# Moving the weight splits and the gated sums between the engines of a two-phase expert kernel

## The chip, the cores and the metric

The kernel runs on one Trainium2 chip, on all 8 of its cores at once. Each core works on one of the eight sequences, the weights are given to every core, and the cores do not talk to each other. The metric is the device time of the slowest core, in microseconds (us).

## The reference

Eight sequences of 256 tokens with 128 features pass through three residual steps. Everything is float32.

```
x = x + 0.5 * ffn(layernorm(x))
x = x + retrieve(layernorm(x))
x = x + 0.5 * ffn(layernorm(x))

ffn(x):   q, k, v = x@Wq+bq, x@Wk+bk, x@Wv+bv
          x = x + softmax(q k^T / sqrt(128)) v @ Wo + bo
          gates = softmax(x@Wg + bg)                  # 8 experts
          hmid  = relu(x @ W1[e] + b1[e])             # 128 -> 512
          eout  = hmid @ W2[e] + b2[e]                # 512 -> 128
          return x + sum over e of gates[e] * eout[e]
retrieve: ((x*q_scale)(x*k_scale)^T * decay^(s-t-1) for s > t) @ x * out_scale
```

Every expert is applied to every token, and both `ffn` steps use the same weights.

## The kernel before

A core holds its 256 tokens with the features on the partitions. The program has two **phases**, `k` = 0 and 1, one for each `ffn`, with the retrieval between them. A phase is an attention part and an **expert stage**.

The expert stage computes in pairs of hidden tiles: 8 experts, 4 tiles of 128 hidden units each, two tiles to a **pair** `p`, so 16 pairs, and expert `e` has pairs 2e and 2e+1. Every float32 factor is split into a high half in the float32r type and a low half, which is the factor less its high half, and a product is three matmuls: low weight by high input, high by high, high weight by low input. For a pair the engines do this:

- TensorE: `up(p)`, 6 matmuls of 256 columns into a bank of `up_ps`, and four pairs later (`LAG`) `down(p)`, 6 matmuls into `down_ps[e % 4]`. In a step of its loop `up(p)` is followed by `down(p - 4)`.
- ScalarE: `relu(p)`, two activations from `up_ps` into `hF`.
- ScalarE or VectorE: `hi(p)`, the cast of `hF` into `hhi`. Before the change ScalarE does it for the pairs in `HI_ON_ACT`, VectorE for the other ten.
- VectorE: `lo(p)`, `hF` less `hhi` into `hlo`.
- The last pair is cut into halves (`end_hi`, `end_lo`).

When an expert's two pairs are through, VectorE multiplies its sum by its gate (`gate`, at the pairs in `GATE_AT`) and GpSimd adds the product to `facc` (`add`). `finish` treats the last expert. `down` of expert e+4 may overwrite a bank when expert e's gate has read it.

The gates are 8 rows of 256. They go out to a tensor in HBM, `gate_rows`, and come back to all partitions in two DMAs of four experts each, `gbc`. SyncE issues these DMAs. Its queue also carries all the loads, in this order: `xs`, `pcol`, `ident`, `wattn`, eight times `wraw` (one expert's W1 and W2, 512 KB), `shp`. It is one queue, and `gate_rows` and `gbc` go into it behind those.

The weights come in once, in phase 0, and are split once. Before the change their high halves `w1hi`, `w2hi` are cast by VectorE and ScalarE, and GpSimd makes the low halves of the experts 0 to 6, VectorE those of expert 7.

The order of the work on an engine is the order in which its block is written. Waits are semaphores, and an engine does nothing behind an instruction that waits.

Of the kernel before, what the change touches and what calls it, by code (L numbers as in the profile page):

```python
# [46 lines left out]
GATE_AT = (9, 10, 11, 12, 13, 14)  # L47
HI_ON_ACT = (9, 10, 12, 13, 14)
# [3 lines left out]
EARLY_SPLITS = 5  # L52
SPLIT_AT = ((2, 5), (6, 7), (8, 9))

LOWS_AT = (8, 9)


def macaron(nc, x, experts, attn_weights, params, identity, decay_shapes, out, gate_rows):
    ctx = ExitStack()
    with ctx:  # L60
# [6 lines left out]
        def sem(name):  # L67
# [5 lines left out]
        w1hi = sb("w1hi", [P, NE, HID], F32R)  # L73
        w1lo = sb("w1lo", [P, NE, HID], F32R)
        w2hi = sb("w2hi", [P, NE, HID], F32R)
        w2lo = sb("w2lo", [P, NE, HID], F32R)
# [48 lines left out]
        gated = sb("gated", [P, 2, SEQ])  # L125
# [13 lines left out]
        side = down_ps[2:]  # L139

# [14 lines left out]
        w1hi_done, w2hi_done, w1lo_done, w2lo_done = (  # L155
            [sem(f"{n}_done{e}") for e in range(NE)] for n in ("w1hi", "w2hi", "w1lo", "w2lo"))
# [18 lines left out]
        up_ready, relu_done, hi_act_done, hi_vec_done, lo_done = (  # L175
            sem(n) for n in ("up_ready", "relu_done", "hi_act_done", "hi_vec_done", "lo_done"))
# [12 lines left out]

        def hi_of(k, p):  # L190

            on_act = p in HI_ON_ACT
            by_act = sum(j <= p for j in HI_ON_ACT)
            count = k * len(HI_ON_ACT) + by_act if on_act else k * (NPAIR - 1 - len(HI_ON_ACT)) + p + 1 - by_act
            return (hi_act_done if on_act else hi_vec_done), count
# [27 lines left out]
        def _(pe):  # L223
# [54 lines left out]
            def up_high(k, p, i):  # L278
# [3 lines left out]
                if k == 0 and d == 0:  # L282
                    pe.wait_ge(w1hi_done[e], 1)
                    pe.wait_ge(w1lo_done[e], 1)
# [21 lines left out]
            def down(k, p):  # L306
                G = NPAIR * k + p
                e = p // PPE
                if k == 0 and p % PPE == 0:
                    pe.wait_ge(w2hi_done[e], 1)  # L310
                    pe.wait_ge(w2lo_done[e], 1)
                if p % PPE == 0:

                    if e >= 4:
                        pe.wait_ge(gate_done, (NE - 1) * k + e - 3)
                    if e == 3:

                        pe.wait_ge(gT_done, k + 1)
                dst = down_ps[e % 4][:, 0:SEQ]
                end = p == NPAIR - 1  # L320
                if not end:
                    pe.wait_ge(*hi_of(k, p))
# [106 lines left out]
        def _(act):  # L429
            def split_w1_hi(e):  # L430
                act.wait_ge(w_in[e], 16)
                act.copy(w1hi[:, e, :], wraw[:, e, 0, :]).then_inc(w1hi_done[e], 1)

            def split_w2_hi(e):
                act.wait_ge(w_in[e], 16)
                act.copy(w2hi[:, e, :], wraw[:, e, 1, :]).then_inc(w2hi_done[e], 1)  # L436

            def split_w_hi(e):
                split_w1_hi(e)
                split_w2_hi(e)  # L440

            def attention(k):
# [17 lines left out]
                if k == 0:  # L460
                    split_w_hi(1)

# [10 lines left out]

            def relu(k, p):
                G = NPAIR * k + p
                act.wait_ge(up_ready, G + 1)
                if G >= NH:

                    act.wait_ge(lo_done, (G - NH + 1) - (G - NH + 1) // NPAIR)
                for i in range(PAIR):  # L480
                    n = p * PAIR + i
                    act.activation(hF[:, G % NH, i * SEQ:(i + 1) * SEQ], up_ps[G % NU][:, i * SEQ:(i + 1) * SEQ], ACT.Relu,  # L482
                                   bias=pcol[:, COL_B1 + n:COL_B1 + n + 1]).then_inc(relu_done, 1)

            def hi(k, p):
# [5 lines left out]
                act.copy(hhi[:, G % NH, :], hF[:, G % NH, :]).then_inc(hi_act_done, 1)  # L491
# [23 lines left out]
            for k in range(PHASES):  # L515
                attention(k)
                if k == 0:
                    split_w2_hi(3)
                    split_w_hi(4)
                for p in range(NPAIR):  # L520
# [5 lines left out]
                    if p in HI_ON_ACT:  # L526
                        hi(k, p)
                    if k == 0:
                        for e in range(EARLY_SPLITS, NE):
                            if p == SPLIT_AT[e - EARLY_SPLITS][0]:  # L530
                                split_w1_hi(e)
                            if p == SPLIT_AT[e - EARLY_SPLITS][1]:
                                split_w2_hi(e)
                end_hi(k)
                if k == 0:

                    act.wait_ge(shapes_in, 16)
                    act.wait_ge(log_decay_done, 1)
                    act.activation(dpow[:, :, :], shp[:, 1, :, :], ACT.Exp, scale=log_decay).then_inc(dpow_done, 1)
# [13 lines left out]
        def _(dve):  # L553
            def split_w1_hi(e):
                dve.wait_ge(w_in[e], 16)
                dve.tensor_copy(w1hi[:, e, :], wraw[:, e, 0, :]).then_inc(w1hi_done[e], 1)  # L556

            def split_w2_hi(e):
                dve.wait_ge(w_in[e], 16)
                dve.tensor_copy(w2hi[:, e, :], wraw[:, e, 1, :]).then_inc(w2hi_done[e], 1)  # L560

            def split_w_lo(lo, raw, hi, hi_done, lo_done):
                dve.wait_ge(hi_done, 1)
                dve.tensor_tensor(lo, raw, hi.bitcast(F32), ALU.subtract).then_inc(lo_done, 1)
# [24 lines left out]
            def attention(k):  # L589
# [5 lines left out]
                if k == 0:  # L595
# [5 lines left out]
                    split_w1_hi(0)  # L601
# [8 lines left out]
                if k == 0:  # L610
                    split_w2_hi(0)

# [287 lines left out]
```

## Time and profile before

| | before |
|---|---|
| runs | 92.36, 92.96, 92.27 us, median 92.36 us |
| span of the profiled execution (core 6, the slowest) | 90.6 us |
| spans of all cores | 89.4 to 90.6 us |
| what lies around the span, against the median | 1.8 us |
| busy PE, DVE, ACT, POOL | 76.8, 70.6, 51.4, 39.2 us |
| expert stage of phase 0, of phase 1 | 18.5 to 50.2 us, 62.9 to 87.5 us |
| DMA | 7.42 MB, of which the loads fill 3 to 22 us |

The page has no time of its own for the profiled execution, so its span of 90.6 us stands beside the median of 92.36 us of the runs, and the 1.8 us between them is the launch and the end around the span. A time in the trace counts from the start of the span. A busy PE tells little, since matmuls overlap: two that follow each other directly start 0.117 us apart and each is booked with 0.28 us. The start times are what counts. The two stages do the same matmuls, which makes phase 1 the yardstick for phase 0.

### The profile page before, as it was taken

How to read it: one execution, taken by the hardware profiler on the slowest of the kernel's cores; microseconds unless marked ns; L12 is line 12 of the kernel's file. 1: busy time of each engine (PE TensorE's matmuls, PEld its weight loads, DVE VectorE, ACT ScalarE, POOL GpSimd, SP SyncE). 2: the span in 40 equal slices, each digit the busy share in tenths (PEclk: the TensorE clock that was granted, in tenths of full speed). 3: DMA queues.
4: the chain of work that ended last, by engine and by line, in shares of the span. 5: the costliest groups of instructions: out<-in, count | busy, mean ns of one | idle time of the engine just before them, and what ended most of it. 6: DMA issues, size and time to landing. Idle time of an engine off the chain costs nothing. (4 is left out here: it accounts for less than half of the span.)

```text
span 90.6 us, 1678 instructions; the slowest of 8 cores (89.4 to 90.6 us)
## 1 busy us (share of the span) xinstructions
PE 76.8 (85%) x569; PEld 70.8 (78%) x569; DVE 70.6 (78%) x161; ACT 51.4 (57%) x127; POOL 39.2 (43%) x43
## 2 busy tenths in 40 slices
PE   4938885589557997989988996999999999999980
PEld 4827774479537976979867995889999999999960
DVE  1055689999999999999997795574499999993950
ACT  6008494706993678877930411462497749799200
POOL 1042479899975572044786613000000001776440
PEclk9996699999999999999999999999999999999997
DMA  1789999991000940000000000000000095000001
GB/s 37 90 241 195 338 315 329 335 305 61 7 4 0 264 199 4 0 7 0 0 0 0 0 0 0 0 7 0 0 0 4 0 270 204 0 0 0 0 4 58
DMA packets 2632, 7.42 MB, mean 82 GB/s; under 512 B 432, under 2 KB 832, under 8 KB 2624
## 3 DMA queue, kind: packets, MB, share of 16 engines
q1 hardware_dynamic: 2624, 7.32, 27.1%
q8 instruction: 4, 0.07, 0.3%
q14 instruction: 4, 0.03, 0.1%
HBM read 7.18 MB, written 0.15 MB: 81 GB/s over the span
## 5 line engine op out<-in xcount | busy, mean ns | idle before, releaser
L482 ACT ACTIVATE hF<-up_ps,pcol 128x256 f32<-128x256 f32 x64 | 26.3, 477 | 12.3 <-PE up_ps L295 12.2
L819 POOL TENSOR_TENSOR facc<-facc,gated 128x256 f32<-128x256 f32 x12 | 12.8, 1065 | 30.5 <-DVE gated L694 29.6
L660 DVE TENSOR_TENSOR hlo<-hF,hhi 128x512 fp32r<-128x512 f32 x30 | 24.4, 813 | 1.6 <-ACT hhi L491 0.2
L348 PE MATMUL down_ps<-hlo,w2hi 128*128 128x256 f32 x64 | 19.0, 297 | 4.1 <-DVE hlo L660 3.5
L289 PE MATMUL up_ps<-zhi,w1lo 128*128 128x256 f32 x64 | 18.0, 283 | 1.5 <-DVE zhi L630 1.5
L342 PE MATMUL down_ps<-hhi,w2lo 128*128 128x256 f32 x64 | 18.3, 288 | 0.3 <-DVE gated L694 0.3
L343 PE MATMUL down_ps<-hhi,w2hi 128*128 128x256 f32 x64 | 17.8, 280 | 0.0
L290 PE MATMUL up_ps<-zhi,w1hi 128*128 128x256 f32 x64 | 17.8, 280 | 0.0
L295 PE MATMUL up_ps<-zlo,w1hi 128*128 128x256 f32 x64 | 17.7, 282 | 0.0
L348 PEld LDWEIGHTS down_ps<-hlo,w2hi 128*128 128x128 f32 x64 | 12.0, 188 | 6.1 <-DVE hlo L660 5.4
L289 PEld LDWEIGHTS up_ps<-zhi,w1lo 128*128 128x128 f32 x64 | 12.0, 188 | 1.8 <-DVE zhi L630 1.7
L227 PE MATMUL up_ps<-zeros 128*128 128x256 f32 x63 | 11.7, 329 | 1.2 <-DVE zeros L750 1.2
L342 PEld LDWEIGHTS down_ps<-hhi,w2lo 128*128 128x128 f32 x64 | 12.0, 188 | 0.9 <-issue 0.5
L643 DVE CAST hhi<-hF 128x512 fp32r<-128x512 f32 x20 | 11.6, 579 | 0.9 <-ACT hF L482 0.9
L290 PEld LDWEIGHTS up_ps<-zhi,w1hi 128*128 128x128 f32 x64 | 12.0, 188 | 0.0
L343 PEld LDWEIGHTS down_ps<-hhi,w2hi 128*128 128x128 f32 x64 | 12.0, 188 | 0.0
L806 POOL TENSOR_TENSOR w1lo<-wraw,w1hi 128x512 fp32r<-128x512 f32 x7 | 9.9, 1412 | 4.9 <-DVE w1hi L556 3.5
L295 PEld LDWEIGHTS up_ps<-zlo,w1hi 128*128 128x128 f32 x64 | 11.9, 188 | 0.0
L808 POOL TENSOR_TENSOR w2lo<-wraw,w2hi 128x512 fp32r<-128x512 f32 x7 | 9.8, 1396 | 2.1 <-ACT w2hi L436 1.6
L227 PEld LDWEIGHTS up_ps<-zeros 128*128 128x128 f32 x63 | 9.7, 224 | 1.2 <-DVE zeros L750 1.2
L694 DVE SCALAR_TENSOR_TENSOR gated<-down_ps,pcol,gbc 128x256 f32<-128x256 f32 x14 | 6.6, 475 | 1.2 <-PE down_ps L348 1.2
L491 ACT CAST hhi<-hF 128x512 fp32r<-128x512 f32 x10 | 6.2, 622 | 0.3
(131 smaller groups left out, 106.4 us busy)
## 6 DMA issues: line engine op xcount, KB each, us to landing
wraw<-experts SPq DMA_DIRECT2D x8, 512.0 KB, 10.8
gbc<-gate_rows SPq DMA_DIRECT2D x4, 512.0 KB, 5.2
shp<-decay_shapes SPq DMA_DIRECT2D x1, 384.0 KB, 14.2
wattn<-attn_weights SPq DMA_DIRECT2D x1, 260.0 KB, 4.3
xs<-x_rows SPq DMA_DIRECT2D x1, 128.0 KB, 2.3
out_rows<-xs SPq DMA_DIRECT2D x1, 128.0 KB, 1.7
ident_t<-identity SPq DMA_DIRECT2D x1, 64.0 KB, 3.5
gate_rows<-gT SPq DMA_DIRECT2D x2, 8.0 KB
```

The lines of the kernel that those rows point to most:

```text
L227: pe.matmul(up_ps[2][:, 0:SEQ], zeros[:, 0:P], zeros[:, :], start=True, stop=True)
L289: pe.matmul(dst, w1lo[:, e, tile(d)], zhi[:, :], start=True, stop=False)
L290: pe.matmul(dst, w1hi[:, e, tile(d)], zhi[:, :], start=False, stop=False)
L295: last = pe.matmul(up_ps[(NPAIR * k + p) % NU][:, i * SEQ:(i + 1) * SEQ], w1hi[:, e, tile(d)], zlo[:, :], start=False, stop=True)
L342: pe.matmul(dst, w2lo[:, e, tile(d)], hhi[:, G % NH, cols], start=(d == 0), stop=False)
L343: pe.matmul(dst, w2hi[:, e, tile(d)], hhi[:, G % NH, cols], start=False, stop=False)
L348: return pe.matmul(dst, w2hi[:, e, tile(d)], hlo[:, G % NH, i * SEQ:(i + 1) * SEQ], start=False, stop=(d == DQ - 1))
L482: act.activation(hF[:, G % NH, i * SEQ:(i + 1) * SEQ], up_ps[G % NU][:, i * SEQ:(i + 1) * SEQ], ACT.Relu, bias=pcol[:, COL_B1 + n:COL_B1 + ...
L643: dve.tensor_copy(hhi[:, G % NH, :], hF[:, G % NH, :]).then_inc(hi_vec_done, 1)
L660: dve.tensor_tensor(hlo[:, G % NH, :], hF[:, G % NH, :], hhi[:, G % NH, :].bitcast(F32), ALU.subtract).then_inc(lo_done, 1)
L806: pool.tensor_tensor(w1lo[:, e, :], wraw[:, e, 0, :], w1hi[:, e, :].bitcast(F32), ALU.subtract).then_inc(w1lo_done[e], 1)
L819: pool.tensor_tensor(facc[:, :], facc[:, :], gated[:, e % 2, :], ALU.add).then_inc(sum_done, 1)
```

## The change

GpSimd leaves the expert stages, and the casts of the weights leave ScalarE and VectorE:

- The high halves of the weights come by eight DMAs from HBM that GpSimd issues and that convert to float32r on the way (`cast_w_hi`, into `whi`). `wraw` is loaded as before, since the low half needs it. So the weights are read from HBM twice.
- All low halves of the weights are made on VectorE (`split_w1_lo`, `split_w2_lo`), each waiting for both loads of its expert.
- ScalarE makes `hi(p)` for all pairs, VectorE for none.
- VectorE does `add` right behind `gate`. The product stays in PSUM, in the unused half of the expert's bank, and `down` of expert e+4 now waits for the sum rather than the gate. `gate` moves from pairs 9 to 14 to pairs 8 to 12 and 14, and stands behind `lo` rather than ahead of it.
- `dpow` moves on ScalarE from behind the last pair to pair 11 of phase 0.

```diff
-GATE_AT = (9, 10, 11, 12, 13, 14)
-HI_ON_ACT = (9, 10, 12, 13, 14)
+GATE_AT = (8, 9, 10, 11, 12, 14)
-EARLY_SPLITS = 5
-SPLIT_AT = ((2, 5), (6, 7), (8, 9))
-LOWS_AT = (8, 9)
+EARLY_CASTS = 3
+EARLY_SPLITS = 3
+SPLIT_AT = ((1, 2), (3, 4), (5, 6), (7, 8), (9, 10))
+DPOW_AT = 11
...
+        gated = [b[:, SEQ:2 * SEQ] for b in down_ps]
...
-                        pe.wait_ge(gate_done, (NE - 1) * k + e - 3)
+                        pe.wait_ge(sum_done, (NE - 2) * k + e - 3)
...
-                    if p in HI_ON_ACT:
+                    if p < NPAIR - 1:
                         hi(k, p)
...
+            def split_w1_lo(e):
                 dve.wait_ge(w_in[e], 16)
+                dve.wait_ge(whi_in[e], 16)
+                dve.tensor_tensor(w1lo[:, e, :], wraw[:, e, 0, :], w1hi[:, e, :].bitcast(F32), ALU.subtract).then_inc(w1lo_done[e], 1)
...
                 for p in range(NPAIR):
-                    if p not in HI_ON_ACT and p < NPAIR - 1:
-                        hi(k, p)
                     if p == 0:
                         gate_sum(k)
+                    if p < NPAIR - 1:
+                        lo(k, p)
                     for e in range(NE - 2):
                         if p == GATE_AT[e]:
                             gate(k, e)
-                    if p < NPAIR - 1:
-                        lo(k, p)
+                            add(k, e)
...
+            def cast_w_hi(e):
+                pool.dma_start(whi[:, e, :, :], experts[:, e, :, :]).then_inc(whi_in[e], 16)
...
+            pool.wait_ge(x_in, 16)
+            cast_w_hi(0)
             pool.wait_ge(euler_set, 1)
...
-            for e in range(NE - 1):
-                split_w_lo(e)
+            for e in range(1, NE):
+                cast_w_hi(e)
```

ScalarE in the expert stage of phase 1, before: ten pairs are `relu` (`hF`) alone.

```order
L482 ACTIVATE hF<-up_ps,pcol 128x256 x2
L504 ACTIVATE lex<-lsh 128x16
L482 ACTIVATE hF<-up_ps,pcol 128x256 x8
L508 COPY gT<-down_ps 8x256
L482 ACTIVATE hF<-up_ps,pcol 128x256 x10
L491 CAST hhi<-hF 128x512
```

The same place after the change:

```order
L467 ACTIVATE hF<-up_ps,pcol 128x256 x2
L489 ACTIVATE lex<-lsh 128x16
L476 CAST hhi<-hF 128x512
L467 ACTIVATE hF<-up_ps,pcol 128x256 x2
L476 CAST hhi<-hF 128x512
L467 ACTIVATE hF<-up_ps,pcol 128x256 x2
L476 CAST hhi<-hF 128x512
```

Behind every `relu` now stands the cast of its pair, from the first pair on.

VectorE in the expert stage of phase 0, around the pairs 8 to 10, before: the sums (`facc`) are not here, and of the weights only expert 7's low halves are.

```order
L660 TENSOR_TENSOR hlo<-hF,hhi 128x512
L564 TENSOR_TENSOR w1lo<-wraw,w1hi 128x512
L694 SCALAR_TENSOR_TENSOR gated<-down_ps,pcol,gbc 128x256
L660 TENSOR_TENSOR hlo<-hF,hhi 128x512
L564 TENSOR_TENSOR w2lo<-wraw,w2hi 128x512
L694 SCALAR_TENSOR_TENSOR gated<-down_ps,pcol,gbc 128x256
L660 TENSOR_TENSOR hlo<-hF,hhi 128x512
```

After, from `lo(8)` on; the first row with `gbc` is the first instruction that waits for the gates' return:

```order
L623 TENSOR_TENSOR hlo<-hF,hhi 128x512
L654 SCALAR_TENSOR_TENSOR down_ps<-down_ps,pcol,gbc 128x256
L666 TENSOR_TENSOR facc<-down_ps,facc 128x256
L539 TENSOR_TENSOR wlo<-wraw,whi 128x512
L623 TENSOR_TENSOR hlo<-hF,hhi 128x512
L654 SCALAR_TENSOR_TENSOR down_ps<-down_ps,pcol,gbc 128x256
L666 TENSOR_TENSOR facc<-down_ps,facc 128x256
L534 TENSOR_TENSOR wlo<-wraw,whi 128x512
L623 TENSOR_TENSOR hlo<-hF,hhi 128x512
```

A pair here has up to four VectorE instructions, and the low halves of the experts 6 and 7 stand behind the first gate.

GpSimd after the change, from its second memset on, where fourteen subtractions and fourteen additions (two of them in halves) are gone:

```order
L789 MEMSET euler 128x1
L786 DMA whi<-experts 128x1024
L794 ISA
L794 TENSOR_TENSOR dcy<-euler,dcy 128x1
L782 TENSOR_TENSOR rstd<-var_eps,mhalf 128x2
L798 TENSOR_SCALAR center<-ident_t 128x128
L786 DMA whi<-experts 128x1024 x7
L804 TENSOR_TENSOR facc<-facc,x2T 128x256
```

The first casting DMA stands ahead of the power (`dcy`, `rstd`) that the first normalisation needs, the other seven behind it.

## Rows read from the trace of the kernel before

**Rows 1.** Spans and granted clock: the slowest core.

```profile
core 6: 90.6 us, clock 0.975
```

**Rows 2.** The page: busy time of each engine, and the chain by engine.

```profile
PE 76.8 (85%) x569; PEld 70.8 (78%) x569; DVE 70.6 (78%) x161; ACT 51.4 (57%) x127; POOL 39.2 (43%) x43
...
PE 30%; DVE 6%; issue 2%; POOL 1%; ACT 1%; DVEq 0%
```

**Rows 3.** The two stages: window, length, busy by engine, PEclk, DMA share, GB/s.

```profile
18.50:50.20 31.70, 27.30 (x204) 24.78 (x205) 30.59 (x50) 20.53 (x48) 20.73 (x19) 1.00 0.17 57
62.90:87.50 24.60, 24.54 (x205) 24.01 (x204) 20.42 (x45) 16.67 (x41) 7.41 (x8) 1.00 0.14 44
```

**Rows 4.** Waits of TensorE: who waited for whom, us, times, longest.

```profile
PE down_ps L348 <- DVE hlo L660: 3.5, 6, 1.2
PE up_ps L289 <- DVE zhi L630: 1.5, 1, 1.5
```

**Rows 5.** Groups by line: lo in the stage of phase 0, then of phase 1.

```profile
L660 DVE TENSOR_TENSOR hlo<-hF,hhi 128x512 fp32r<-128x512 f32 x15 | 13.9, 927 | 0.5
...
L660 DVE TENSOR_TENSOR hlo<-hF,hhi 128x512 fp32r<-128x512 f32 x15 | 10.5, 699 | 1.1 <-ACT hhi L491 0.2
```

**Rows 6.** VectorE in time, attention of phase 0: start us, us, instruction.

```profile
14.87 1.49 DVE L556 CAST w1hi<-wraw 128x512 fp32r<-128x512 f32 x1
16.28 0.41 DVE L560 CAST w2hi<-wraw 128x512 fp32r<-128x512 f32 x1
...
18.03 0.28 DVE L630 TENSOR_TENSOR zhi<-up_ps,ub 128x128 fp32r<-128x128 f32 x1
```

**Rows 7.** ScalarE in time, expert stage of phase 1.

```profile
64.64 0.84 ACT L482 ACTIVATE hF<-up_ps,pcol 128x256 f32<-128x256 f32 x2 [2.84 <-PE up_ps L295]
...
80.16 0.84 ACT L482 ACTIVATE hF<-up_ps,pcol 128x256 f32<-128x256 f32 x2
81.03 0.62 ACT L491 CAST hhi<-hF 128x512 fp32r<-128x512 f32 x1
81.57 0.84 ACT L482 ACTIVATE hF<-up_ps,pcol 128x256 f32<-128x256 f32 x2
...
82.99 0.84 ACT L482 ACTIVATE hF<-up_ps,pcol 128x256 f32<-128x256 f32 x2
83.72 0.71 ACT L500 CAST hhi<-hF 128x256 fp32r<-128x256 f32 x2
```

**Rows 8.** VectorE in time: the end of phase 0, then phase 1.

```profile
49.58 0.61 DVE L703 SCALAR_TENSOR_TENSOR end_gated<-down_ps,pcol,gbc 128x128 f32<-128x128 f32 x2 [0.48 <-PE down_ps L348]
...
75.29 0.69 DVE L660 TENSOR_TENSOR hlo<-hF,hhi 128x512 fp32r<-128x512 f32 x1
75.89 0.48 DVE L694 SCALAR_TENSOR_TENSOR gated<-down_ps,pcol,gbc 128x256 f32<-128x256 f32 x1
76.29 0.68 DVE L660 TENSOR_TENSOR hlo<-hF,hhi 128x512 fp32r<-128x512 f32 x1
...
86.87 0.61 DVE L703 SCALAR_TENSOR_TENSOR end_gated<-down_ps,pcol,gbc 128x128 f32<-128x128 f32 x2 [0.48 <-PE down_ps L348]
```

**Rows 9.** DMA: one window of the load (columns as in rows 3), shp and gbc to landing.

```profile
9.00:11.30 2.30, 2.04 (x12) 1.74 (x12) 1.41 (x4) 1.04 (x4) 0.90 (x1) 0.60 0.97 335
...
shp<-decay_shapes SPq DMA_DIRECT2D x1, 384.0 KB, 14.2
...
DMA to landing us min/median/max: 4.7/5.2/5.8
```

**Rows 10.** SyncE's queue in time.

```profile
7.83 0.71 SPq L208 DMA_DIRECT2D shp<-decay_shapes  x1
26.13 0.35 SPq L212 DMA_DIRECT2D gate_rows<-gT  x1
27.44 0.82 SPq L216 DMA_DIRECT2D gbc<-gate_rows  x2
```

**Rows 11.** GpSimd in time: the start.

```profile
5.48 0.56 POOL L830 TENSOR_TENSOR dcy<-euler,dcy 128x1 f32<-128x1 f32 x1 [4.63 <-DVE dcy L756]
```

More of the change, by code:

```diff
@@ L188, in macaron @@
         block = ctx.enter_context(nc.Block())
[L190 to L195, printed above, removed]
         def tile(t):
@@ L429, in _ @@
         def _(act):
[L430 to L440, printed above, removed]
             def attention(k):
@@ L525, in _ @@
                         gates_T(k)
-                    if p in HI_ON_ACT:
+                    if p < NPAIR - 1:
                         hi(k, p)
[L528 to L533, printed above, removed]
+                    if k == 0 and p == DPOW_AT:
+                        act.wait_ge(shapes_in, 16)
+                        act.wait_ge(log_decay_done, 1)
+                        act.activation(dpow[:, :, :], shp[:, 1, :, :], ACT.Exp, scale=log_decay).then_inc(dpow_done, 1)
                 end_hi(k)
                 if k == 0:
-                    act.wait_ge(shapes_in, 16)
-                    act.wait_ge(log_decay_done, 1)
-                    act.activation(dpow[:, :, :], shp[:, 1, :, :], ACT.Exp, scale=log_decay).then_inc(dpow_done, 1)
                     for t in (1, 0):
@@ L690, in gate, with add @@
                     dve.wait_ge(gbc_in[e * GATE_HALVES // NE], 16 * (k + 1))
-                if e >= 2:
-                    dve.wait_ge(sum_done, (NE - 2) * k + e - 1)
-                dve.scalar_tensor_tensor(out=gated[:, e % 2, :], in0=down_ps[e % 4][:, 0:SEQ],
+                dve.scalar_tensor_tensor(out=gated[e % 4], in0=down_ps[e % 4][:, 0:SEQ],
                                          scalar=pcol[:, COL_B2 + e:COL_B2 + e + 1], in1=gbc[:, e, :],
                                          op0=ALU.add, op1=ALU.mult).then_inc(gate_done, 1)
+            def add(k, e):
+                dve.wait_ge(gate_done, (NE - 1) * k + e + 1)
+                if k == 0 and e == 0:
+                    dve.wait_ge(x2T_added, 1)
+                if e >= 1:
+                    dve.wait_ge(sum_done, (NE - 2) * k + e)
+                if e < NE - 2:
+                    dve.tensor_tensor(facc[:, :], gated[e % 4], facc[:, :], ALU.add).then_inc(sum_done, 1)
+                else:
+                    for t in (1, 0):
+                        dve.tensor_tensor(facc[:, tile(t)], gated[e % 4][:, tile(t)], facc[:, tile(t)], ALU.add
+                                          ).then_inc(end_sum_done, 1)
             def finish(k):
@@ L779, in _ @@
                             gate(k, e)
-                    if p < NPAIR - 1:
-                        lo(k, p)
-                    e = NE - 1
-                    if k == 0 and p == LOWS_AT[0]:
-                        split_w_lo(w1lo[:, e, :], wraw[:, e, 0, :], w1hi[:, e, :], w1hi_done[e], w1lo_done[e])
-                    if k == 0 and p == LOWS_AT[1]:
-                        split_w_lo(w2lo[:, e, :], wraw[:, e, 1, :], w2hi[:, e, :], w2hi_done[e], w2lo_done[e])
+                            add(k, e)
+                    if k == 0:
+                        for e in range(EARLY_SPLITS, NE):
+                            if p == SPLIT_AT[e - EARLY_SPLITS][0]:
+                                split_w1_lo(e)
+                            if p == SPLIT_AT[e - EARLY_SPLITS][1]:
+                                split_w2_lo(e)
                     if p == 0:
                         gate_norm(k)
-                end_lo(k, 0)
+                for i in range(PAIR):
+                    end_lo(k, i)
                 gate(k, NE - 2)
-                end_lo(k, 1)
+                add(k, NE - 2)
                 finish(k)
```

110 lines of the change are left out of this document (39 added, 71 removed).

## The prediction

> **What bounds the kernel now.** I read the spans first: core 6, the slowest, takes 90.6 us [rows 1], against a median of 92.36 us of the runs, so 1.76 us lie around the span, and I add what the span gains or loses to the median. The page gives no engine as full over the whole span, and the chain lies mostly on TensorE [rows 2]. So I cut it by stage. The two expert stages do the same matmuls, yet one takes 31.7 us and the other 24.6 us; in the long one VectorE is busy for 30.59 of 31.70 us and GpSimd for 20.73 us, in the short one TensorE is busy for 24.54 of 24.60 us [rows 3]. The reader is to see that phase 0 is bound by VectorE, with TensorE waiting 3.5 us for `hlo` and 1.5 us for `zhi` [rows 4], and phase 1 by TensorE. The reason for VectorE's load is in the groups: the same 15 subtractions into `hlo` take 927 ns each beside GpSimd's work in phase 0 and 699 ns in phase 1 [rows 5], and in the attention part a cast takes 1.49 us where the next takes 0.41 us [rows 6]. VectorE is slowed while GpSimd computes. The Trainium skill (SBUF — State Buffer, section on SBUF's two separate sides) gives this as a port pair that VectorE and GpSimd hold for a whole instruction, one blocking the other; by that rule, these rows agree.
>
> **What the change gives in phase 0.** Taking GpSimd out should bring the subtractions from 927 to 699 ns, 15 x 0.228 = 3.4 us, and ten casts at 0.41 us leave VectorE, 4.1 us at least. In the attention part two stretched casts and one plain one (14.87 to 18.03 us) [rows 6] go from ahead of `zhi`; in their place stand two subtractions of 0.60 us. If their data is there, `zhi` comes some 2 us sooner. These gains are real only if nothing else is late. So I ask what is late next, and that is data.
>
> **The load.** In a window of the load the DMA engines are busy for 0.97 of the time at 335 GB/s [rows 9]: one stream already fills them. The queue ends with `shp`, issued at 7.83 us and landed 14.2 us later, at 22.0 us [rows 9, 10]. The casting DMAs add eight times 512 KB, 4.19 MB, and at 335 GB/s that is 12.5 us: everything has landed at 34.5 us. How a casting DMA fares, no row shows. Below, it can't cost less than its bytes unless the engines have reserve, and 0.97 says they have almost none. Above, it could run at half rate, 25 us. I take the full rate, the only one that a row shows. Who of the two queues is served first isn't shown either: SyncE's own could be done at 22.0 us as now, or last, at 34.5 us. From about 8 us both have some 4 MB left, so an even share ends them together; I take 34 us, and keep 22 us as the other end.
>
> **The gates behind the load.** SyncE's queue carries `gate_rows` and `gbc` behind the weights. Before, `gate_rows` was issued at 26.13 us, when the queue had been empty for 4 us, and `gbc` 1.3 us later; that landed after 4.7 to 5.8 us [rows 9, 10]. Now the gates are ready at about the same time, but the queue still holds weights and `shp`. `gate_rows` lands at about 34 us, `gbc` is issued there, and its first half lands at 34 + 5.0 = 39.0 us. VectorE has reached the first `gate`, at pair 8, by some 32 us: with the stage starting at 16 to 17 us its 8 pairs at TensorE's pace of 1.41 us and the latency of a pair end there, and expert 6's weights, the last that it needs before, are in at 31 us by the even share. It waits 6 to 7 us, and behind the gate are queued `lo` of the pairs 9 to 14 and the low halves w2 of expert 6 and both of expert 7.
>
> From there VectorE is the bound. Start to start, `hlo` takes 0.60 us and the gate 0.40 us [rows 8]; a weight's low half is the same form as `hlo`, 0.60 us. The new sum, half from PSUM, is not shown; it lies between 0.34 us (a subtraction of that size from SBUF) and the gate's 0.47 us; I take the gate's 0.40 us, plus 0.10 us for the wait on the product: 0.90 us for both. Then: pair 8, 0.90 + 0.60 (w2 of expert 6); pairs 9 and 10, each 0.60 + 0.90 + 0.60; pairs 11, 12 and 14, each 1.50; pair 13, 0.60; the two halves of the last pair 0.7; the last gate and its sum in halves 1.0; `finish` 0.6. The sum is 1.5 + 4.2 + 4.5 + 0.6 + 0.7 + 1.0 + 0.6 = 13.1 us, and phase 0 ends at 39.0 + 13.1 = 52.1 us. Before, it ended at 49.58 + 0.61 = 50.19 us [rows 8]. **Phase 0: +1.9 us.** TensorE has 11 blocks of 0.70 us to do in those 13.1 us, 7.7 us, and is covered; after a wait of 6 us its granted clock may fall to 0.60, as in the window of rows 9, and at half speed it would need 15.4 us: up to 2.3 us more, kept for the range.
>
> **Phase 1.** There is no load and no GpSimd to be rid of: `hlo` is at 699 ns already. What changes is ScalarE. A pair with its `relu` and its cast takes 81.57 - 80.16 = 1.41 us there, the two activations, the wait for them, and 0.54 us for the cast [rows 7]. TensorE's pair is 12 x 0.117 = 1.40 us, but TensorE makes the first four `up` without a `down` between them, so that its last `up` comes three pairs early. Before, ScalarE followed it: first `relu` at 64.64 us, last at 82.99 us [rows 7], 18.35 us for 15 pairs, since ten had no cast. Now 15 pairs take 15 x 1.41 = 21.15 us, and the evacuation of the gates adds 0.1: the last `relu` starts at 85.9 us, 2.9 us later, and the last cast ends at 84.43 + 2.9 = 87.3 us [rows 7]. VectorE, with 1.50 us for a pair with gate and sum against 1.41 us, lags a little more: `lo(8)` ends at 78.1 us, pairs 8 to 12 end at 85.0, pair 14 at 87.5, the halves of the last pair at 88.2, the gate and the sum at 89.2, `finish` at 89.8 us. Before it ended at 86.87 + 0.61 = 87.48 us [rows 8]. **Phase 1: +2.3 us.** The first `down` that needs a sum (pair 8) waits for it some 1.2 us on TensorE; that lies under ScalarE's tail and costs nothing.
>
> **Small edits, at nothing.** GpSimd issues the first cast at 3 us, when `xs` is in, and its next instruction is due at 5.48 us after 4.63 us of idleness [rows 11]: 2.4 us of cover; a longer issue would shift `rstd` and all after it by the excess. `dpow` at pair 11 lies under VectorE's bound. The wait for the first cast ahead of `nmx` is hidden by what is lost anyway, since the phase's end hangs on the gates' return. The retrieval between the phases is unchanged.
>
> **Sum.** 92.36 + 1.9 + 2.3 = 96.56, forecast 96.5 us, slower.
>
> **Rivals.**
> *SyncE's queue is not held back.* If the casts get the lesser share or are issued slowly, `shp` lands near 22 us, the gates return at 32 us as now, and VectorE doesn't wait. Then phase 0 goes by ScalarE and VectorE: stage start 16.5 us, first `relu` 1.74 us later as in phase 1, 15 pairs of 1.41 us, 0.6 for the gates' evacuation and `dpow`, and the 3.8 us from the last `relu` to the end: 43.8 us. That is 6.4 us gained, less 2.3 us in phase 1: 92.36 - 4.1 = 88.3 us. For it: the weights of expert 7 would still be in time, being needed at 33 us and later. Against it: two queues with work waiting and nothing that prefers one. It decides when the gates return before 37 us.
> *In between.* The queue drains at 26 to 31 us and the gates return at 33 to 37 us: 90 to 94 us.
> *The cast runs slower than a copy.* At half rate it adds 25 us to the load, all has landed at 47 us, gates at 52 us, phase 0 ends at 65 us; at three quarters of the rate, 4.2 us more than the forecast: 100 to 109 us. For it: a conversion of every element is work that a copy doesn't do. Against it: no row.
>
> The Trainium skill (DMA: Bandwidth & Descriptors, section on queues, rings and completion order) says that each DMA engine takes turns between the queues that have work, a packet at a time. By that rule the even share holds, and the sum is the forecast's; no row here has two data queues at once. The same skill (SBUF — State Buffer, the box on VectorE blocking DMA) says that descriptors issued by GpSimd can't be written while VectorE runs a two-port operation. By that rule the casts would be somewhat later in the attention part, and the first rival a little likelier; no row here shows it.
>
> **How the numbers follow.** Forecast with its queue of gates 0.50 (94 to 99 us), first rival 0.23, between 0.10, slow cast 0.17. The range from 88.3 to 99.5 us leaves out most of the slow cast and little else. A change within 1% is about what a measurement can't tell from none. Faster by over 1% (under 91.4 us): first rival and half of the between, 0.28. Within 1%: 0.05. Slower: 0.67.
>
> **What the profile would show.** Right: DMA busy until 33 to 35 us; `gate_rows` issued at 24 to 26 us and its wait on SyncE 8 to 10 us instead of 1; VectorE's first `gate` after an idle time of 5 us or more at 38 to 40 us; `hlo` at 0.69 us in both phases; in phase 1 ScalarE without gaps at 1.41 us a pair and the last `relu` some 21 us behind the first. Wrong: a short wait of SyncE for `gate_rows` (first rival), DMA busy beyond 36 us (slow cast), or a phase 1 that isn't longer, which would refute ScalarE's bound.

## The result, and the profile after

| | before | after |
|---|---|---|
| median of the runs | 92.51 us (92.27 to 92.96, 4 runs) | 98.6 us (98.28 and 98.97, of 4 runs) |
| ratio, with its interval | 1 | 1.066 (1.061 to 1.070) |
| span of the slowest core, profiled execution | 90.6 us [rows 1] | 97.2 us (core 5; 98.97 us in all) |
| spans of all cores | 89.4 to 90.6 us | 93.7 to 97.2 us |
| end of phase 0 and length of phase 1, median of the cores | 49.8 and 37.3 us | 52.8 and 39.3 us |

The kernel became slower by 6.1 us where 4.1 us were forecast. Medians and ratios leave out executions in which some cores had a lower granted clock than the rest (here those of 99.54 and 100.05 us), and for e1 and e2 the medians over the cores leave out the half of the chip with such cores. The kernel before runs beside every experiment again, so its median differs a little from batch to batch.

The first view is again the page, core 5: busy time by engine, the queues, and the issues with their time to landing.

```profile
PE 79.6 (82%) x569; PEld 73.9 (76%) x569; DVE 62.8 (65%) x166; ACT 56.1 (58%) x136; POOL 10.0 (10%) x21
...
q0 software_dynamic: 1152, 4.19, 14.1%
...
PE 30%; DMA 25%; DVE 17%; ACT 12%; issue 11%; POOLq 1%; POOL 1%; DVEq 0%; ACTq 0%
...
wraw<-experts SPq DMA_DIRECT2D x8, 512.0 KB, 17.7
whi<-experts POOLq DMA_DIRECT2D x8, 512.0 KB, 22.3
...
shp<-decay_shapes SPq DMA_DIRECT2D x1, 384.0 KB, 28.6
```

VectorE lost 7.8 us of work and GpSimd 29 us [rows 2], and still all got slower: a quarter of the chain is now DMA. The chain of before can't be set against it, since its shares add up to 40% of the span: it goes back to 53.2 us and holds nothing of phase 0. After the change it runs from the start through the first casting DMA (12.90 us), the gates' way out (5.65 us) and `gbc` (4.12 us). `shp`, the last of SyncE's queue, takes 28.6 us to landing instead of 14.2 [rows 9].

The windows of the load and of the two stages answer to rows 3 and 9 (length, busy time of each engine, PEclk, DMA share, GB/s):

```profile
9.00:11.30 2.30, 2.30 (x15) 2.14 (x14) 0.96 (x3) 0.73 (x2) 0.25 (x1) 1.00 1.01 344
18.00:20.30 2.30, 1.90 (x9) 1.74 (x10) 2.06 (x5) 1.22 (x5) 0.00 (x0) 0.50 1.09 310
...
21.00:54.80 33.80, 28.39 (x211) 26.57 (x210) 27.93 (x60) 22.70 (x52) 2.23 (x2) 0.96 0.53 165
69.30:94.20 24.90, 23.85 (x193) 22.66 (x191) 17.45 (x38) 21.98 (x51) 0.00 (x0) 1.00 0.11 44
```

In phase 0 no engine is full any more, so something is waited for. SyncE's queue in time (against rows 10), then its longest waits:

```profile
31.36 0.35 SPq L204 DMA_DIRECT2D gate_rows<-gT  x1
37.02 0.82 SPq L208 DMA_DIRECT2D gbc<-gate_rows  x2
76.01 0.28 SPq L204 DMA_DIRECT2D gate_rows<-gT  x1
77.40 0.79 SPq L208 DMA_DIRECT2D gbc<-gate_rows  x2
```

```profile
SPq L208 <- DMA gate_rows<-gT: 6.4, 2, 5.3
```

The same 8 KB go out in 5.7 us in phase 0 and in 1.4 us in phase 1, start to start. VectorE in time, from the first instruction that waits for a casting DMA to the end of the stages (against rows 6 and 8):

```profile
16.13 0.69 DVE L534 TENSOR_TENSOR wlo<-wraw,whi 128x512 fp32r<-128x512 f32 x1 [5.55 <-DMA whi<-experts]
16.74 0.75 DVE L588 TENSOR_REDUCE nmx<-down_ps 128x1 f32<-128x256 f32 x2
...
20.87 0.29 DVE L602 TENSOR_TENSOR zhi<-up_ps,ub 128x128 fp32r<-128x128 f32 x1 [0.66 <-PE up_ps L265]
...
37.51 0.69 DVE L623 TENSOR_TENSOR hlo<-hF,hhi 128x512 fp32r<-128x512 f32 x1
41.24 0.49 DVE L654 SCALAR_TENSOR_TENSOR down_ps<-down_ps,pcol,gbc 128x256 f32<-128x256 f32 x1 [3.03 <-DMA gbc<-gate_rows]
41.77 0.42 DVE L666 TENSOR_TENSOR facc<-down_ps,facc 128x256 f32<-128x256 f32 x1
42.11 0.68 DVE L539 TENSOR_TENSOR wlo<-wraw,whi 128x512 fp32r<-128x512 f32 x1
42.70 1.50 DVE L623 TENSOR_TENSOR hlo<-hF,hhi 128x512 fp32r<-128x512 f32 x1
44.13 0.48 DVE L654 SCALAR_TENSOR_TENSOR down_ps<-down_ps,pcol,gbc 128x256 f32<-128x256 f32 x1
...
54.23 0.60 DVE L678 SCALAR_TENSOR_TENSOR end_gated<-down_ps,pcol,gbc 128x128 f32<-128x128 f32 x2
...
93.56 0.60 DVE L678 SCALAR_TENSOR_TENSOR end_gated<-down_ps,pcol,gbc 128x128 f32<-128x128 f32 x2
```

Two waits for DMA stand there: 5.55 us ahead of `nmx`, which starts at 16.74 us (before: 12.07 us on the core of the rows), and 3.03 us ahead of the first gate. From the gate to the end of phase 0 VectorE works almost without a gap (13.35 of 13.59 us). ScalarE in phase 1 (against rows 7), and VectorE's group there:

```profile
69.34 0.84 ACT L467 ACTIVATE hF<-up_ps,pcol 128x256 f32<-128x256 f32 x2 [2.85 <-PE up_ps L287]
...
86.13 0.83 ACT L467 ACTIVATE hF<-up_ps,pcol 128x256 f32<-128x256 f32 x2
87.00 0.62 ACT L476 CAST hhi<-hF 128x512 fp32r<-128x512 f32 x1
87.52 0.83 ACT L467 ACTIVATE hF<-up_ps,pcol 128x256 f32<-128x256 f32 x2
...
90.30 0.83 ACT L467 ACTIVATE hF<-up_ps,pcol 128x256 f32<-128x256 f32 x2
```

```profile
L623 DVE TENSOR_TENSOR hlo<-hF,hhi 128x512 fp32r<-128x512 f32 x15 | 10.3, 689 | 6.2 <-ACT hhi L476 6.2
```

ScalarE takes 1.39 us a pair, and VectorE waits 6.2 us for its casts. Both stages together: the end of phase 0 moved from 50.19 to 54.83 us (+4.64), and from one `end_gated` to the other it is 39.33 instead of 37.29 us [rows 8] (+2.04); 6.68 us in all, against 6.6 us in the spans. By the medians over the cores it is 3.0 us and 2.1 us; the rest is that core 5 lies further behind the others than core 6 did before.

### The profile page after: what moved, and what is told of

The parts are those of the page before. It is cut to its first block, busy times and chain, and to the rows that moved or that the text cites. A ratio compares the mean times of both kernels' runs of the same rounds, so it can differ in the third digit from the quotient of the medians.

```text
span 97.2 us, 1672 instructions; the slowest of 8 cores (93.7 to 97.2 us)
## 1 busy us (share of the span) xinstructions
PE 79.6 (82%) x569; PEld 73.9 (76%) x569; DVE 62.8 (65%) x166; ACT 56.1 (58%) x136; POOL 10.0 (10%) x21
## 4 chain that ended last, share of the span: by engine, by line
PE 30%; DMA 25%; DVE 17%; ACT 12%; issue 11%; POOLq 1%; POOL 1%; DVEq 0%; ACTq 0%
DMA whi<-experts 13%; ACT hF L467 7%; DMA gate_rows<-gT 6%; DVE down_ps L654 5%; DMA gbc<-gate_rows 4%; DVE hlo L623 4%; PE up_ps L281 4%; PE up_ps L282 3%; PE up_ps L287 3%; ACT hhi L476 3%; PE down_ps L333 3%; PE up_ps L219 2%; PE down_ps L339 2%; DMA xs<-x_rows 2%; PE down_ps L334 2%
## 5 line engine op out<-in xcount | busy, mean ns | idle before, releaser
L333 PE MATMUL down_ps<-hhi,wlo 128*128 128x256 f32 x64 | 18.3, 287 | 3.4 <-issue 3.0
L339 PE MATMUL down_ps<-hlo,whi 128*128 128x256 f32 x64 | 19.0, 299 | 1.6 <-DVE hlo L623 1.4
L476 ACT CAST hhi<-hF 128x512 fp32r<-128x512 f32 x30 | 18.6, 620 | 0.8
L281 PE MATMUL up_ps<-zhi,wlo 128*128 128x256 f32 x64 | 18.4, 287 | 0.8 <-issue 0.8
L282 PE MATMUL up_ps<-zhi,whi 128*128 128x256 f32 x64 | 18.1, 284 | 0.0
L334 PE MATMUL down_ps<-hhi,whi 128*128 128x256 f32 x64 | 17.9, 281 | 0.0
L287 PE MATMUL up_ps<-zlo,whi 128*128 128x256 f32 x64 | 17.8, 282 | 0.0
L281 PEld LDWEIGHTS up_ps<-zhi,wlo 128*128 128x128 f32 x64 | 12.3, 193 | 1.1 <-issue 0.9
L282 PEld LDWEIGHTS up_ps<-zhi,whi 128*128 128x128 f32 x64 | 12.3, 192 | 0.0
L334 PEld LDWEIGHTS down_ps<-hhi,whi 128*128 128x128 f32 x64 | 12.1, 188 | 0.0
## 6 DMA issues: line engine op xcount, KB each, us to landing
shp<-decay_shapes SPq DMA_DIRECT2D x1, 384.0 KB, 28.6
```

The costliest lines, as they stand in the source:

```text
L281: pe.matmul(dst, w1lo[:, e, tile(d)], zhi[:, :], start=True, stop=False)
L282: pe.matmul(dst, w1hi[:, e, tile(d)], zhi[:, :], start=False, stop=False)
L287: last = pe.matmul(up_ps[(NPAIR * k + p) % NU][:, i * SEQ:(i + 1) * SEQ], w1hi[:, e, tile(d)], zlo[:, :], start=False, stop=True)
L333: pe.matmul(dst, w2lo[:, e, tile(d)], hhi[:, G % NH, cols], start=(d == 0), stop=False)
L334: pe.matmul(dst, w2hi[:, e, tile(d)], hhi[:, G % NH, cols], start=False, stop=False)
L339: return pe.matmul(dst, w2hi[:, e, tile(d)], hlo[:, G % NH, i * SEQ:(i + 1) * SEQ], start=False, stop=(d == DQ - 1))
```

## The experiments

In ten kernels I asked for the cause of each part. The table has, for the profiled execution of each and as the median over its cores, when `nmx` starts, when `gate_rows` is issued, when it is back (`gbc` issued), when `shp`, the last of SyncE's load, has landed, the first gate, and the end of phase 0, all in us.

| kernel | `nmx` | `gate_rows` issued | `gbc` issued | `shp` landed | first gate | end of phase 0 |
|---|---|---|---|---|---|---|
| before | 11.7 | 26.0 | 27.4 | 21.3 | 38.6 | 49.8 |
| after | 15.8 | 29.9 | 35.6 | 35.9 | 39.8 | 52.8 |
| e1, gates on ScalarE's queue | 15.9 | 30.0 | 35.0 | 35.8 | 40.9 | 53.7 |
| e2, casts of phase 1 back | 15.8 | 29.6 | 36.1 | 36.1 | 40.2 | 53.2 |
| e3, first cast local | 11.7 | 26.5 | 33.1 | 33.0 | 37.9 | 50.7 |
| e4, no second read | 11.3 | 23.9 | 25.3 | 21.7 | 30.7 | 43.5 |
| e5, plain copy | 11.2 | 26.8 | 33.0 | 33.7 | 38.2 | 51.0 |
| e6, all on SyncE's queue | 11.1 | 23.7 | 34.2 | 34.1 | 38.7 | 51.5 |
| e7, way out on its own queue | 11.1 | 27.3 | 32.8 | 33.5 | 38.0 | 51.3 |
| e8, half the casts local | 11.0 | 25.3 | 29.5 | 29.3 | 34.2 | 47.2 |
| e9, as e6, way out on its own queue | 11.0 | 23.6 | 29.9 | 33.8 | 35.8 | 48.6 |
| e10, as e8, with two moves | 11.1 | 25.2 | 28.9 | 29.2 | 33.7 | 45.2 |

**e1: the gates on a queue of their own.** ScalarE issues `gate_rows` and `gbc` of phase 0.

```diff
+            def gates_back():
+                act.wait_ge(gate_rows_out, 16)
...
+                    if k == 0 and p == GATES_EVAC_AT + 1:
+                        gates_back()
```

> The changed kernel with one edit: in phase 0 the gates' way out and back (gate_rows, then gbc) is issued by ScalarE on its own queue, right behind the copy of the gates and one pair later; phase 1 as it was. Theory A (the gates stand behind the weights in SyncE's queue): the first gate, at 41.24 us in the changed kernel, comes when the round trip begun at 31.4 us ends, 37.5 to 39 us, and the time falls by 2 to 3.5 us. Rival B (all DMAs are held by full engines until the load ends near 37 us, whatever the queue): the first gate stays at 40.5 us or later and the time moves by less than 1 us.

Measured: 98.95 us, ratio 1.075 (1.067 to 1.083) to the kernel before, so nothing is gained on the change. The way out takes 5.0 us on the empty queue, in place of 5.7 us. ScalarE itself pays for the wait (core 4), and VectorE, which needs its casts, comes to the first gate at 40.9 us, when `gbc` is already there:

```profile
30.62 0.54 ACTq L496 DMA_DIRECT2D gate_rows<-gT  x1
...
35.58 0.83 ACTq L502 DMA_DIRECT2D gbc<-gate_rows  x2
36.51 0.84 ACT L467 ACTIVATE hF<-up_ps,pcol 128x256 f32<-128x256 f32 x2 [3.29 <-DMA gate_rows<-gT]
```

So it is not only the load queued ahead of it on SyncE's queue that makes the gates late.

**e2: phase 1 as before, phase 0 as after.** VectorE casts ten pairs of phase 1 again; the sums stay on VectorE.

```diff
+HI_ON_DVE = ((), (0, 1, 2, 3, 4, 5, 6, 7, 8, 11))
...
+                    if p in HI_ON_DVE[k]:
+                        hi(k, p)
```

> The changed kernel with one edit: in phase 1 VectorE casts the high halves of the pairs 0 to 8 and 11, as in the kernel before; phase 0 as it was, sums still on VectorE. Theory A (phase 1 is bound by ScalarE at 1.39 us a pair): the stretch from the end of phase 0 to the last end_gated falls from 39.3 us to about 37.5 us, the last relu is 18 to 19 us behind the first instead of 21, and the time falls by 1.5 to 2 us. Rival B (phase 1's loss is the gate and sum on VectorE, 1.46 us a pair): no gain, or a loss, since VectorE gets ten casts of 0.41 us more.

Measured: 96.67 us, ratio 1.047 (1.041 to 1.052). From one `end_gated` to the other it is 37.25 us again (after: 39.34). All of phase 1's loss comes from the casts on ScalarE, and the sums on VectorE cost nothing there.

**e3: the first cast local.** VectorE casts expert 0's high halves, and seven casting DMAs are left.

```diff
-                dve.wait_ge(whi_in[e], 16)
+                if e:
+                    dve.wait_ge(whi_in[e], 16)
+                else:
+                    dve.tensor_copy(w1hi[:, 0, :], wraw[:, 0, 0, :]).then_inc(whi0_done, 1)
```

> The changed kernel with one edit: the high halves of expert 0 are cast by VectorE from wraw, ahead of their subtractions, and the first casting DMA is dropped, so seven are left. Theory A (the end of phase 0 hangs on the gates behind the load; the 5.55 us that VectorE waits for the first cast are hidden by it): nmx starts near 12 us instead of 16.74 us, yet the first gate comes only about 1.6 to 2 us sooner, for the 512 KB less, and the time falls by 1.5 to 2.5 us. Rival B (the attention part is what delays phase 0): the time falls by 4.5 us or more.

Measured: 95.52 us, ratio 1.034 (1.029 to 1.038), which is 3.0 us less than the change by the ratios. `nmx` starts 4.1 us sooner, and what stands ahead of it is 0.42 us of casting instead of 5.55 us of waiting:

```profile
10.61 0.42 DVE L540 CAST whi<-wraw 128x512 fp32r<-128x512 f32 x1
11.06 0.69 DVE L542 TENSOR_TENSOR wlo<-wraw,whi 128x512 fp32r<-128x512 f32 x1
11.67 0.75 DVE L600 TENSOR_REDUCE nmx<-down_ps 128x1 f32<-128x256 f32 x2
```

The end of phase 0 moves by 2.1 us, and the time by 3.0 us. Two things changed at once, the wait and the 512 KB that are no longer loaded, and e3 can't tell them apart. The bytes alone could give the 2.1 us: eight second reads put the load's end off from 21.7 us (e4) to 35.9 us, 1.8 us each. The gates are back at 33.1 us, with the load's end at 33.0 us, though they went out 3.4 us sooner. The wait isn't gone altogether either: ahead of `zhi` VectorE now waits 2.6 us for expert 1's cast (core 7). The end of phase 0 is what theory A expects, the time lies between the two theories.

**e4: no second read.** The high half of expert 0, cast locally, stands for the high halves of all experts; the products are then not those of the reference.

```diff
-                pe.matmul(dst, w1hi[:, e, tile(d)], zhi[:, :], start=False, stop=False)
+                pe.matmul(dst, w1hi[:, 0, tile(d)], zhi[:, :], start=False, stop=False)
...
-            for e in range(1, NE):
-                cast_w_hi(e)
```

> The kernel of the experiment before, with the second read of the weights left out altogether: no casting DMA, and the high halves of expert 0 stand for those of all experts, so the output is not the reference's; all other instructions stay. Theory A (what phase 0 loses is the load): the queue is empty at 22 us, the first gate does not wait, phase 0 ends at 43 to 45 us, and the time is 88 to 90 us. Rival B (VectorE's work in phase 0 is too much by itself): phase 0 ends at 49 us or later and the time stays above 94 us.

Measured: 88.30 us, ratio 0.956 (0.951 to 0.961). `shp` lands at 21.7 us, as before the change, the gates are back 1.4 us after they go out, and phase 0 ends at 43.5 us. This is the first rival of the prediction, made to happen: it gave 43.8 us and 88.3 us. Everything that phase 0 lost hangs on the second read. As no engine casts the other experts' high halves in its place, e4 is a bound and not a kernel to be used.

**e5: a plain copy in place of the cast.** Seven DMAs of the same bytes from GpSimd, without a change of type. As in e4 the high half of expert 0 stands for all, but `lo` of a weight still waits for its copy.

```diff
-                pool.dma_start(whi[:, e, :, :], experts[:, e, :, :]).then_inc(whi_in[e], 16)
+                pool.dma_start(wcopy[:, e, :, :], experts[:, e, :, :]).then_inc(whi_in[e], 16)
```

> The kernel of e3_first_cast_local with its seven casting DMAs turned into plain copies of the same bytes, from the same queue of GpSimd, into a tile that nobody reads; expert 0's high halves stand for all, and the low half takes up the rest. Same instructions, waits and bytes. Theory A (a cast costs what its bytes cost): shp lands 25 to 26 us after its issue, as in e3 (25.5 us), and the time stays at 95 to 96 us. Rival B (the conversion slows the engines, which is why the load took until 36.9 us and not 34): shp lands at least 1.5 us sooner and the time falls by 1.5 us or more.

Measured: 96.07 us, ratio 1.037 (1.031 to 1.043), against 1.034 for e3. The conversion costs nothing beside its bytes that these runs could tell.

**e6: the plain copies on SyncE's queue**, each behind its expert's `wraw`, so that one queue carries the whole load.

```diff
+                if e:
+                    sp.dma_start(wcopy[:, e, :, :], experts[:, e, :, :]).then_inc(whi_in[e], 16)
```

> The kernel before this one with the seven extra copies on SyncE's own queue, each right behind the load of its expert, GpSimd issuing none. Theory A (the bytes fill the engines, whoever issues them): shp lands at 33 to 34 us, the time stays within 1 us of the kernel with two queues. Rival B (two queues slow each other): the load ends 1.5 us or more sooner and the time falls with it.

Measured: 96.57 us, ratio 1.044 (1.041 to 1.047), and `shp` lands at 34.1 us, against 33.7 in e5. Two queues are not what makes the load long. But `gate_rows`, now issued at 23.7 us, takes 10.5 us on this queue: here it does wait for all that stands ahead of it. It went out 3.1 us sooner than in e5, and phase 0 ends no sooner (51.5 against 51.0 us).

**e7: e3, with the gates' way out on ScalarE's queue**, while SyncE waits for it and issues `gbc`.

```diff
+                if k == 0:
+                    act.wait_ge(gT_done, 1)
+                    act.dma_start(gate_rows[0], gT[:, :]).then_inc(gate_rows_out, 16)
```

> The kernel of e3_first_cast_local with one edit: in phase 0 the 8 KB of gate_rows are issued by ScalarE on its own queue and SyncE waits for them and issues gbc as before, so no engine but SyncE is held up. In e3 the way out took 5.5 to 8.6 us on SyncE's queue against 1.3 us in phase 1. Theory A (first come, first served within SyncE's queue): it takes 3 us or less here, and gbc, still behind the rest of the weights, starts at about the same time as before. Rival B (the engines are full, and a transfer on any queue is late by 5 us): it takes 5 us or more here too.

Measured: 96.26 us, ratio 1.038 (1.034 to 1.042), no gain over e3. The way out still takes 5.5 us, on a queue that holds nothing else.

**e8: half the casts local.** The high halves of the experts 0 to 3 are cast on VectorE and ScalarE, four casting DMAs are left, and phase 1 is that of e2.

```diff
+            def split_w_hi(e):
+                act.wait_ge(w_in[e], 16)
+                act.copy(w1hi[:, e, :], wraw[:, e, 0, :]).then_inc(whl_done[e], 1)
+                act.copy(w2hi[:, e, :], wraw[:, e, 1, :]).then_inc(whl_done[e], 1)
...
-            for e in range(1, NE):
+            for e in range(4, NE):
                 cast_w_hi(e)
```

> A version made from what the runs showed: high halves of the experts 0 to 3 are cast on chip (0 on VectorE, 1 to 3 on ScalarE, which idles in the attention part), only the experts 4 to 7 are read a second time by casting DMAs (2.1 MB instead of 4.2), and phase 1 has ten casts back on VectorE. Theory A (phase 0 by the load and the gates' return, phase 1 by ScalarE): the load ends near 28 to 30 us, the first gate comes at 32 to 35 us, phase 0 ends at 45 to 47 us, phase 1 takes 37.3 us, and the time is 87 to 90 us, faster than the kernel before. Rival B (VectorE or ScalarE full in phase 0 with the local casts): phase 0 ends at 49 us or later and the time is 91 us or more.

Measured: 90.7 us, ratio 0.980 (0.976 to 0.984): faster than both kernels, than the one before by 2%. The load ends at 29.3 us and the gates are back with it.

**e9: e6, with the gates' way out on ScalarE's empty queue**, some 10 us ahead of the load's end (the edit is that of e7).

> The plain copies of weights on SyncE's queue (as e6_one_queue), and the gates' way out, gate_rows of phase 0, issued by ScalarE on its own empty queue at about 24 us, some 10 us before the load ends at 34. SyncE waits for its landing and issues their way back (gbc). Theory A, each transfer on a queue of its own is late by a fixed amount while the engines are full (5.5 us in e7): gbc is issued at 29 to 30.5 us, and gbc itself is behind the load in SyncE's queue, so that the first gate stays at 38 to 39 us and the time within 1% of e6's 96.6. Rival B, nothing small returns before the load has ended, whichever queue it takes: gbc is issued at 33 us or later, with the load's last landing at 33 to 34.

Measured: 93.45 us in the traced execution and 95.45 us in another, against 92.47 us for the kernel before. These carry no interval; the trace carries the point. ScalarE's queue, then SyncE's (core 3, where `shp` lands at 34.1 us):

```profile
24.25 0.52 ACTq L504 DMA_DIRECT2D gate_rows<-gT  x1
...
31.28 0.80 SPq L213 DMA_DIRECT2D gbc<-gate_rows  x2
```

By the medians it is back after 6.3 us, at 29.9 us, while the load goes on to 33.8 us. Rival B, that nothing small returns before the load ends, has fallen: it had looked right in all runs before, in which the gates went out so late that some 5 us more led to the load's end anyway. Theory A missed one part: against e6 the first gate came 2.9 us sooner, and the time was 3% less, where I expected no gain. `gbc`, issued while the load was still going on, landed about 2 us after the load's end; in e6, issued at its end, about 4.5 us after it.

**e10: e8 with two moves.** ScalarE casts expert 3's weights after the first pair; VectorE has its splits ahead of the gates. It is the splits of the experts 6 and 7 that move; "experts 5 to 8" in the expectation is a slip, as the experts end at 7.

```diff
-SPLIT_AT = ((1, 2), (3, 4), (5, 6), (7, 8), (9, 10))
+SPLIT_AT = ((1, 2), (3, 4), (5, 6), (7, 7), (8, 8))
...
-                    for e in range(2, 4):
-                        split_w_hi(e)
+                    split_w_hi(2)
...
+                    if k == 0 and p == 0:
+                        split_w_hi(3)
```

> e8_mixed_source with two moves: ScalarE casts the high half of expert 3's weights after the first pair of phase 0 rather than ahead of it, where it waited 2.45 us for that weight, and VectorE has its splits of experts 5 to 8 ahead of the gates, so that they fill its wait for the gates' return. Theory A, VectorE's work behind the gates' return sets the end of phase 0, so work moved ahead of the return is gained whole: phase 0 ends 1 to 2 us earlier than e8's 47.2 us, time 88.8 to 89.8 us, ratio to the kernel before 0.96 to 0.97. Rival B, the high halves that experts 5 to 8 need arrive as late as the gates' return at 34 us, so VectorE waits for them instead: phase 0 ends at 47 us or later, time 90.5 or more.

Measured: 87.96 us in the traced execution and 87.44 to 89.51 us in all six, against 92.47 us (92.16 to 92.65, 11 runs): a ratio of 0.948 by the lowest two and of 0.964 by the median of all six (89.13 us), without an interval. Its slowest run is below the fastest of e8 and of the kernel before. VectorE in time:

```profile
33.36 0.68 DVE L568 TENSOR_TENSOR wlo<-wraw,whi 128x512 fp32r<-128x512 f32 x1
34.51 0.49 DVE L690 SCALAR_TENSOR_TENSOR down_ps<-down_ps,pcol,gbc 128x256 f32<-128x256 f32 x1 [0.47 <-DMA gbc<-gate_rows]
...
45.31 0.60 DVE L714 SCALAR_TENSOR_TENSOR end_gated<-down_ps,pcol,gbc 128x128 f32<-128x128 f32 x2
```

The wait for the gates is down to 0.47 us (core 2; 3.32 us on core 6 in e8), since three splits more lie ahead of it, and behind the gate 11.3 us are left where e8 has 13.0 us, by the medians. Three splits at 0.60 us are 1.8 us, about this difference. The first gate came 0.5 us sooner, and whether that is ScalarE's move isn't shown. Phase 0 ends 2.0 us sooner than in e8.

## Why the prediction was right and where it was wrong

**The direction and its mechanism held.** Phase 0 is no longer bound by VectorE's total but by the gates that come back behind a doubled load. e4 shows it from the other side: without the second read the stage takes what the first rival had worked out. The time lies within the stated range, but that range ran from a gain of 4 us to a loss of 7 us and says little. In phase 0 two errors partly cancel, by the medians: the gates came back at 35.6 us where 34 was forecast (+1.6), `gbc` took 4.2 us where 5.0 was forecast (-0.8), and the work behind the gate 12.9 us instead of 13.1.

**Phase 1 held, with a term 0.26 us too large.** Forecast +2.3 us, measured +2.04. ScalarE's pair is 1.39 us where I took 1.41, and the first `relu` to the last takes 20.96 us, forecast 21.15 + 0.1. e2 gives the whole loss back.

**Slow cast: fell.** e5 moves the same bytes without a conversion in the same time. The prediction had named "DMA busy beyond 36 us" as its sign; the load did run to 36.9 us on core 5, with no slow cast behind it.

**The step that failed: "Now the gates are ready at about the same time".** They went out at 29.9 us in place of 26.0, by the medians. The first casting DMA landed 12.9 us after its issue, and behind it VectorE, then TensorE, then the gates stood still: `nmx` was 4.1 us late, and `zhi` came at 20.87 us on core 5 where the stage was to start at 16 to 17 us. For the same reason two more signs missed: SyncE waited 5.3 us for `gate_rows` instead of 8 to 10, and VectorE, which came to the gate late, waited 3.03 us there instead of 6 to 7.

**Whether that wait cost time stays open.** The prediction priced it at nothing: "The wait for the first cast ahead of `nmx` is hidden by what is lost anyway, since the phase's end hangs on the gates' return." I asked there whether the gates' return hides the wait and not whether the wait moves the return. The chain of core 5 does run through it. But on SyncE's queue the gates came back with the end of the load whenever they went out. By the medians they were issued at 23.7, 26.5, 26.8 and 29.9 us, back at 34.2, 33.1, 33.0 and 35.6 us, with the load's end at 34.1, 33.0, 33.7 and 35.9 us (e6, e3, e5, after; e6 has the copies in the same queue). That speaks for the wait being mostly hidden, as the prediction had it. No run keeps all eight second reads and takes the wait away, so its price isn't measured. On a queue of its own it would have one: in e9 the gates went out early and were back early.

**What holds the gates was only half named.** The prediction had `gate_rows` wait in SyncE's queue for the load ahead of it. e6 shows that this exists (10.5 us). But e7 and e9 show 5.5 and 6.3 us on an empty queue while the load runs, against 1.4 us before. After the change the gates went out at 29.9 us and were back at 35.6, with the load's end at 35.9; an empty queue, e1, gave 35.0, with a way out of 5.0 us. So the queue was worth 0.7 us, and the full DMA engines the other 3.6 us of the 4.3 us by which the way out grew.

The Trainium skill (DMA: Bandwidth & Descriptors, Queues, rings and completion order) says that each engine takes turns between its queues, and that the write which reports a DMA's completion lands only after every earlier write of that engine, across its queues. The second rule is in keeping with a return that is late on an empty queue; no run here separates it from slow turns.

**The load's end was too early by 1.9 us.** Forecast 34 us, `shp` landed at 35.9 us by the medians and at 36.9 us on core 5. I had taken the rate of one short window, 335 GB/s, for the whole stretch. On core 5 the engines stay full and yet move less in some windows:

```profile
7.00:13.00 6.00, 5.94 (x36) 5.54 (x35) 1.73 (x7) 1.18 (x4) 2.25 (x5) 1.00 1.04 269
...
19.00:25.00 6.00, 6.00 (x34) 6.00 (x34) 3.49 (x13) 1.06 (x3) 0.74 (x1) 0.59 1.03 248
25.00:31.00 6.00, 5.79 (x49) 5.54 (x49) 5.79 (x12) 5.91 (x16) 0.00 (x0) 1.00 1.03 314
```

The share is above 1 in each, the rate between 248 and 314 GB/s. Why some windows are slower isn't shown; the kernel before has 275 GB/s from 7 to 13 us too, and I should have read that window.

**VectorE's work behind the gate: 13.6 us on core 5, 12.9 by the medians, forecast 13.1.** The gate and its sum take 0.87 us, start to start, as assumed (0.90). On core 5 one `hlo` takes 1.50 us in place of 0.68; `dmask`, the only GpSimd instruction behind the gates, runs beside it:

```profile
42.16 1.49 POOL L807 TENSOR_TENSOR dmask<-dpow,shp 128x384 f32<-128x384 f32 x1 [17.24 <-ACT dpow L513]
```

That it is the cause is argued, not tried; e8 and e10 agree, where a subtraction of 1.32 us (core 6) and one of 1.12 us (core 2) overlap with `dmask`.

**The clock.** I feared for TensorE's clock at the gates' wait. It fell earlier: after 5.45 us of idleness ahead of `attnT` the granted clock was 0.50, the lower level of 1.2 GHz, from 18.0 to 23.0 us.

```profile
18.40 1.15 PE L257 MATMUL down_ps<-ident_t,ex 128*128 128x128 f32 x4 [5.45 <-DVE ex L593]
```

From 24 us on it was 1.00. From `zhi` to the evacuation of the gates it took 9.7 us by the medians, 8.5 us in e4 and e6, where the clock stayed at 1.00: 1.2 us more on the way to the gates. The cores of e3 show the same within one execution: 8.5 us on the cores 3 to 6, whose clock stayed at 1.00, and 9.6 to 9.8 us on the cores 0, 1 and 7, where it fell to 0.50.

**The slowest core.** Against the profiled execution the sum is 2.5 us short. Of this, 1.1 us is phase 0 by the medians (+3.0 where +1.9 was forecast), less 0.3 us of phase 1. The rest is the spread: the slowest core is 2.0 us above the median of its half of the chip after, 0.4 us before. On core 5 the gates went out and came back 1.4 us after the medians, the load landed 1.0 us after them, and the work behind the gate took 0.7 us more. Why it is this core isn't shown.

**What bounded phase 0 before.** The prediction reads the chain of rows 2 as "mostly on TensorE". As said above, this chain holds nothing of phase 0; the bound that the prediction then took for phase 0, VectorE, came from rows 3 and stands.

**Small edits.** GpSimd's first cast took 0.74 us to issue and `dcy` started at 3.98 us, sooner than the 5.48 us of before [rows 11], so its cover was enough.

## What to carry to other kernels

When a load is doubled, ask of every small transfer that shares the DMA engines with it when it goes out and what stands ahead of it in its queue. Then ask the same of a wait that feeds it: a wait that is "hidden behind" a later event is free only if it doesn't move that event. Work that doesn't need a late transfer belongs ahead of the instruction that waits for it, on the engine that is the bound afterwards (e8 to e10: 1.7 us). And where an engine is relieved by reading from HBM a second time, do it for as many pieces as the queues have slack for: with phase 1 as before, four of eight took 90.7 us (e8), all eight 96.7 us (e2). None is the kernel before with 92.6 us, which differs in more than that, since there GpSimd makes the low halves.

## What the runs showed of the hardware

- A write of 8 KB to HBM, from its issue to the issue of the DMA that waits for it, took 1.3 to 1.4 us with idle DMA engines and 5.0 to 6.3 us with full ones on a queue of its own (e1, e7, e9); behind the load in one queue 10.5 us (e6).
- A DMA that converts float32 to float32r landed as a plain one does (the load's end at 33.0 us in e3, at 33.7 us in e5), and GpSimd spent 0.54 to 0.74 us on the issue of each.
- The first of the casting DMAs, 512 KB, needed 12.9 us to landing while two queues were loading; core 5, with all eight cores reading their weights twice, moved 248 to 314 GB/s in windows of 6 us with full engines.
